# Graph attention plus MLP: attention masks by two routes, four mask slots, paired row sums

## The diff under test

Steps go in pairs p = (2p, 2p+1). The even step of a pair still takes the route over ACT and DVE, but ACT now makes the sign (`Sign` with a bias, two instructions); DVE multiplies it by the adjacency and ACT splits it. The masks of the odd step are made by DVE alone, in three `scalar_tensor_tensor`: `mneg` from min(adjacency, threshold) > s in two halves, and `mpos` as (adjacency > 0) - `mneg`. There are four mask slots in place of two. On ACT and DVE the masks of pair p stand ahead of the MLP pieces of pair p-1. TensorE does the features of each step as before, and the row sums of both steps after the features of the odd one. Its order of MLP pieces and the tables of steps are as they were, but for `WEIGHTS_AT`, which now counts pairs. A scale and a threshold for the new signs are worked out before the first block, small tiles are packed together, and the scratch memory of dynamic DMA is set to 1024.

```diff
-RM = 2
+RM = 4
+RS = 2
+NPR = NQ // 2
-WEIGHTS_AT = (0, 1, 3, 5)
+WEIGHTS_AT = (0, 1, 2, 4)
 ...
+            def split_sign(ib, p):
+                q = 2 * p
+                act.wait_ge(signed, ib * NPR + (p + RS + 1))
+                act.wait_ge(masks_free, ib * NQ + (q + 1))
+                src = sign_ring[:, p % RS, :]
+                act.activation(mpos[:, q % RM, :], src, ACT.Relu).then_inc(mask_act, 1)
+                act.activation(mneg[:, q % RM, :], src, ACT.Relu, scale=-1.0).then_inc(mask_act, 1)
 ...
+            def block_act(ib, par, attn, steps, before):
 ...
+                for p in range(NPR):
 ...
+                        if p + 1 < NPR:
+                            sign(ib, par, p + 1)
+                        else:
+                            sign(ib + 1, 1 - par, 0)
+                        split_sign(ib, p)
+                    for q in (2 * p - 2, 2 * p - 1):
+                        if q < 0:
+                            mlp_act(ib - 1, q + NQ, before)
+                        else:
+                            mlp_act(ib, q, steps)
 ...
+            def mask_neg(ib, par, p):
+                q = 2 * p + 1
+                dve.wait_ge(adj_in[q % RA], ib * (16 * NQ // RA) + 16 * (q // RA + 1))
+                dve.wait_ge(masks_free, ib * NQ + (q + 1))
                 for u in range(PAIR):
                     j = PAIR * q + u
+                    cut = slice(u * BLK, (u + 1) * BLK)
+                    dve.scalar_tensor_tensor(out=mneg[:, q % RM, cut], in0=adj_ring[:, q % RA, cut],
+                                             scalar=nu[:, j:j + 1], in1=s_bc[:, par, :],
+                                             op0=ALU.min, op1=ALU.is_gt).then_inc(mask_dve, 1)
+            def mask_pos(ib, p):
+                q = 2 * p + 1
+                dve.wait_ge(mask_dve, ib * (3 * NPR) + (3 * p + 3 * RS + 2))
+                dve.scalar_tensor_tensor(out=mpos[:, q % RM, :], in0=adj_ring[:, q % RA, :], scalar=0.0,
+                                         in1=mneg[:, q % RM, :].bitcast(F32), op0=ALU.is_gt, op1=ALU.subtract
+                                         ).then_inc(mask_dve, 1)
 ...
+            def block_dve(ib, par, attn, steps, before):
 ...
+                    keep_sign(ib, 0)
+                for p in range(NPR):
                     if attn:
+                        mask_neg(ib, par, p)
+                        if p + 1 < NPR:
+                            keep_sign(ib, p + 1)
+                        mask_pos(ib, p)
 ...
+                    for q in (2 * p - 2, 2 * p - 1):
+                        if q < 0:
+                            mlp_dve(ib - 1, q + NQ, before)
+                        else:
+                            mlp_dve(ib, q, steps)
 ...
+            def attention(ib, q):
+                features(ib, q)
+                if q % 2 == 1:
+                    row_sums(ib, q - 1)
+                    row_sums(ib, q)
```

More of the change, by code:

```diff
@@ L22 @@
 SLOPE = 0.2
+GRID = 2.0 ** 24
+TINY = 1e-30
+SPREAD = 4.002
 EPS = 1e-5
@@ L118, in gat_layer @@
         ones = sb("ones", [P, P], F32)
-        negd = sb("negd", [P, NT], F32)
+        nu = sb("nu", [P, NT], F32)
+        nu_bias = sb("nu_bias", [P, NT], F32)
         den_pos = sb("den_pos", [P, NT, 3], BF16)
@@ L127, in gat_layer @@
         stats, mv, rstd = stats_2[:, 0], mv_2[:, 0], rstd_2[:, 0]
-        var_eps = sb("var_eps", [P, TB], F32)
-        minus_half = sb("minus_half", [P, TB], F32)
+        tiles_sb = sb("tiles_sb", [P, 5, TB], F32)
+        var_eps, minus_half, no_nb, den1, rden = [tiles_sb[:, i, :] for i in range(5)]
         KIB = 256
@@ L149, in gat_layer @@
         adj_ring = part(0, 16).bitcast(I32).rearrange("p (r n) -> p r n", r=RA)
-        sign_ring = part(16, 4).bitcast(BF16).rearrange("p (r n) -> p r n", r=RM)
+        sign_ring = part(16, 4).bitcast(BF16).rearrange("p (r n) -> p r n", r=RS)
         s_bc = part(20, 4).rearrange("p (r n) -> p r n", r=2)
@@ L167, in gat_layer @@
         wsb = small[:, 0:KT * FE].rearrange("p (k f) -> p k f", k=KT)
[L168 to L173, removed]
+        spare = small[:, KT * FE:5 * NT]
+        g1, b1, a2 = spare[:, 0:KT], spare[:, KT:2 * KT], spare[0:F, 2 * KT:2 * KT + 2]
+        ln2_sb = sb("ln2_sb", [P, 2 * KT + HT], F32)
+        g2, b2, fc1b = ln2_sb[:, 0:KT], ln2_sb[:, KT:2 * KT], ln2_sb[:, 2 * KT:2 * KT + HT]
         small = small[:, 5 * NT:].rearrange("p (a n) -> p a n", n=NT)
@@ L178, in gat_layer @@
         bd = small[:, 9:11, :]
-        dmax = sb("dmax", [P, 3], F32)
+        dmax = small[:, 4, 0:10]
         warm = sb("warm", [P, 2], F32)
-        no_nb = sb("no_nb", [P, TB], F32)
-        den1 = sb("den1", [P, TB], F32)
-        rden = sb("rden", [P, TB], F32)
         sac_dram = nc.dram_tensor("sac_dram", (3, N), F32, kind="Internal").ap()
@@ L228, in gat_layer @@
         dmax_all = sem("dmax_all")
+        dmax_diag = sem("dmax_diag")
+        scale_chain = sem("scale_chain")
+        u_set = sem("u_set")
+        nu_set = sem("nu_set")
         cols_set = sem("cols_set")
@@ L241, in gat_layer @@
         s_in = [sem("s_in0"), sem("s_in1")]
-        s_free = sem("s_free")
         ac_in = sem("ac_in")
@@ L246, in gat_layer @@
         signed = sem("signed")
-        masks = sem("masks")
+        mask_act = sem("mask_act")
+        mask_dve = sem("mask_dve")
         masks_free = sem("masks_free")
@@ L288, in blocks, with s_loads @@
         def blocks(eng, emit):
-            emit(0, 0, True, ((False, False), (False, False)))
-            emit(1, 1, True, ((False, True), (True, True)))
+            none, back, front, both = (False, False), (True, False), (False, True), (True, True)
+            emit(0, 0, True, (none, none), (none, none))
+            emit(1, 1, True, (front, both), (none, none))
             with eng.Fori(1, NB // 2) as bi:
[L295 to L298, removed]
+                emit(bi * 2, 0, True, (both, both), (both, both))
+                emit(bi * 2 + 1, 1, True, (both, both), (both, both))
+            emit(NB, 0, False, (both, both), (both, both))
+            emit(NB + 1, 1, False, (back, none), (both, both))
+        def s_loads(ib, par):
+            if isinstance(ib, int):
+                return (ib // 2 + 1) * 16
+            return (ib - par) * 8 + 16
         @block.sync
@@ L321, in load_adj @@
             def load_adj(ib, q):
-                sp.wait_ge(signed, ib * NQ + (q + 1))
+                p = q // 2
+                if q % 2 == 0:
+                    sp.wait_ge(signed, ib * NPR + (p + 1))
+                else:
+                    sp.wait_ge(mask_dve, ib * (3 * NPR) + (3 * p + 3))
                 sp.dma_start(adj_ring[:, q % RA, :],
@@ L335, in _, with block_sp @@
                 sp.dma_start(sac_dram[c].rearrange("(t p) -> t p", p=P), sact[:, c, :]).then_inc(sac_out, 16)
-            def block_sp(ib, par, attn, steps):
+            def block_sp(ib, par, attn, steps, before):
                 first = isinstance(ib, int) and ib == 0
@@ L365, in block_sp @@
                                          .broadcast_to([P, BLK])).then_inc(ac_in, 16)
-                        sp.wait_ge(s_free, ib + 1)
+                        sp.wait_ge(sign_made, ib * NPR + RS)
+                        sp.wait_ge(mask_dve, ib * (3 * NPR) + 3 * RS)
                         nxt = (ib + 1) % NB
@@ L421, in _, with block_pool @@
                                fc2_hi[:, 0:HT // 2, :].bitcast(F32), ALU.subtract).then_inc(stage2_read, 1)
-            def block_pool(ib, par, attn, steps):
+            def block_pool(ib, par, attn, steps, before):
                 for half in range(NS):
@@ L453, in _ @@
         def _(act):
-            act.sem_inc(masks, 2 * RM)
+            act.sem_inc(mask_act, RS)
+            act.sem_inc(sign_made, RS)
             act.sem_inc(wh_sb, 4)
@@ L507, in high_weights @@
                     act.copy(wdst[:, tiles, 0:F], full[c][:, tiles, :]).then_inc(hi_copied, 1)
-            def block_act(ib, par, attn, steps):
-                act.activation(warm[:, 1:2], warm[:, 0:1], ACT.Gelu)
[L512 to L517, removed]
-                    if attn:
[L519 to L540, removed]
@@ new lines, in sign @@
+            def sign(ib, par, p):
+                if p == 0:
+                    act.wait_ge(s_in[par], s_loads(ib, par))
+                if isinstance(ib, int) and ib == 0 and p == 0:
+                    act.wait_ge(nu_set, 3)
+                act.wait_ge(mask_act, ib * (2 * NPR) + (2 * p + RS - 2))
+                for u in range(PAIR):
+                    j = 2 * PAIR * p + u
+                    ins = act.activation(sign_ring[:, p % RS, u * BLK:(u + 1) * BLK], s_bc[:, par, :], ACT.Sign,
+                                         bias=nu_bias[:, j:j + 1], scale=GRID)
+                ins.then_inc(sign_made, 1)
@@ new lines, in split_sign, with mlp_act @@
+            def split_sign(ib, p):
[5 more added lines that the diff above has]
```

(149 more changed lines are left out.)

## What the kernel has to compute

```python
h = layernorm(x); Wh = h @ W                              # 8192x64
e = (Wh @ a[:64])[:, None] + (Wh @ a[64:])[None, :]
e = where(e >= 0, e, 0.2 * e)
att = softmax(where(adj > 0, e, -9e15), axis=1)
x = x + (att @ Wh) @ fc_w.T + fc_b
h2 = layernorm(x)
out = x + gelu(h2 @ fc1_w.T + fc1_b) @ fc2_w.T + fc2_b    # hidden width 1024
```

## Baseline

| | |
|---|---|
| median of 3 runs | 1903.68 us (1901.61 to 1910.59) |
| profiled execution, span | 1900.1 us |
| PE busy | 1770.1 us (93%) |
| DVE busy | 1608.9 us (85%) |
| ACT busy | 1305.2 us (69%) |
| POOL busy | 460.2 us (24%) |
| one Gelu instruction, 128x256 (L530) | 464 ns, two for each of 8 pieces of a half |
| one `m_lo` subtraction on POOL (L445) | 844 ns |
| one group of four fc1 products, 128x256 (L949) | 0.48 us from start to start, three groups to a piece |
| one fc2 product, 128x512 (L965) | 0.23 us from start to start, six to a piece |

### Its profile

How to read it: one execution, slowest core, us unless ns; L and a number is a source line. 1 busy time by engine, 2 the same in 40 slices (tenths; PEclk the granted TensorE clock), 3 DMA queues, 4 the chain that set the end, 5 groups by cost and what they waited for, 6 DMA issues and landing times.

```text
span 1900.1 us, 32717 instructions
## 1 busy us (share of the span) xinstructions
PE 1770.1 (93%) x10286; PEld 1253.2 (66%) x10286; DVE 1608.9 (85%) x2404; ACT 1305.2 (69%) x1733; POOL 460.2 (24%) x414
## 2 busy tenths in 40 slices
PE   6978779999989998999999998999989998999998
PEld 6865336666666666766666666666666666666677
DVE  7869898989888998889888998889888988889831
ACT  4546567777767777777767776777767776777732
POOL 1120112222212222222222222222212122222222
PEclk9976689999999999999999999999999999999999
DMA  5515656565655555565556555565646555465510
GB/s 210 201 36 205 216 192 200 184 206 178 206 173 188 181 192 185 172 204 188 206 171 206 173 185 176 181 206 178 210 163 216 174 194 170 169 205 186 185 46 22
DMA packets 96151, 339.02 MB, mean 178 GB/s; under 512 B 11747, under 2 KB 12067, under 8 KB 93926
## 3 DMA queue, kind: packets, MB, share of 16 engines
q1 hardware_dynamic: 95974, 336.82, 52.8%
HBM read 319.90 MB, written 16.88 MB: 177 GB/s over the span
## 4 chain that ended last, share of the span: by engine, by line
issue 62%; POOL 15%; PE 14%; DVE 5%; ACT 2%; DMA 1%; POOLq 0%; SPq 0%; ACTq 0%; DVEq 0%; PEldq 0%
POOL m_lo L445 9%; POOL arena L435 5%; PE bank L848 3%; PE bank L949 3%; PE bank L965 3%; DVE arena L714 1%; PE bank L895 1%; DVE arena L702 1%; PE bank L834 1%; PE bank L896 1%; PE bank L903 1%; DMA arena<-in_adj_tiles 1%; DMA arena<-in_fc_wt 1%; ACT mneg L523 0%; ACT mpos L522 0%
## 5 line engine op out<-in xcount | busy, mean ns | idle before, releaser
L522 ACT ACTIVATE mpos<-arena 128x1024 fp32r<-128x1024 bf16 x512 | 542.3, 1059 | 297.1 <-PE bank L903 152.9
L714 DVE SCALAR_TENSOR_TENSOR arena<-arena 128x1024 bf16<-128x1024 int32 x512 | 674.1, 1317 | 29.6 <-DVE arena L750 4.5
L702 DVE TENSOR_SCALAR arena<-arena,negd 128x512 bf16<-128x512 f32 x1024 | 532.5, 562 | 105.5 <-ACT mneg L523 90.8
L523 ACT ACTIVATE mneg<-arena 128x1024 fp32r<-128x1024 bf16 x512 | 535.6, 1046 | 0.0
L895 PE MATMUL bank<-mpos,wpos 128*128 128x512 f32 x1024 | 458.6, 448 | 53.4 <-ACT mneg L523 28.7
L445 POOL TENSOR_TENSOR m_lo<-arena,m_hi 128x256 fp32r<-128x256 f32 x256 | 215.0, 844 | 927.0 <-ACT m_hi L532 927.0
L896 PE MATMUL bank<-mneg,wneg 128*128 128x512 f32 x1024 | 415.4, 406 | 0.0
L895 PEld LDWEIGHTS bank<-mpos,wpos 128*128 128x128 f32 x1024 | 199.5, 195 | 144.1 <-ACT mneg L523 39.9
L530 ACT ACTIVATE arena<-bank,fc_bias 128x256 f32<-128x256 f32 x256 | 118.7, 464 | 189.1 <-PE bank L949 165.2
L965 PE MATMUL bank<-fc_hi,m_hi 128*128 128x512 f32 x512 | 229.2, 448 | 11.6 <-POOL m_lo L445 10.1
L896 PEld LDWEIGHTS bank<-mneg,wneg 128*128 128x128 f32 x1024 | 200.7, 196 | 43.7 <-issue 14.4
(11 more groups left out here) (112 smaller groups left out, 1854.9 us busy)
## 6 DMA issues: line engine op xcount, KB each, us to landing
arena<-in_adj_tiles SPq DMA_DIRECT2D x512, 512.0 KB, 3.4
xin<-in_x SPq DMA_DIRECT2D x16, 1024.0 KB, 4.9
arena<-in_x SPq DMA_DIRECT2D x32, 512.0 KB, 4.5
out<-arena SPq DMA_DIRECT2D x32, 512.0 KB, 4.9
arena<-sac_dram SPq DMA_DIRECT2D x49, 256.0 KB, 6.9
arena<-in_fc_wt SPq DMA_DIRECT2D x2, 2048.0 KB, 9.8
fcw<-in_fc_wt SPq DMA_DIRECT2D x2, 128.0 KB, 2.8
arena<-in_fc_b SPq DMA_DIRECT2D x1, 256.0 KB, 4.4
```

The costliest lines, as they stand in the source:

```text
L522: act.activation(mpos[:, q % RM, :], src, ACT.Relu, scale=2.0).then_inc(masks, 1)
L523: act.activation(mneg[:, q % RM, :], src, ACT.Relu, scale=-2.0).then_inc(masks, 1)
L702: ins = dve.tensor_scalar(sign_ring[:, q % RM, u * BLK:(u + 1) * BLK], s_bc[:, par, :], negd[:, j:j + 1], 0.5, ALU.is_ge, ALU.subtract)
L714: dve.scalar_tensor_tensor(out=sign_ring[:, q % RM, :], in0=adj_ring[:, q % RA, :], scalar=0.0, in1=sign_ring[:, q % RM, :], op0=ALU.is_gt ...
```

## A guess before measuring

TensorE, busy 93% of the span, was taken to bound the steady blocks. New waits of 420 us, less about 65 for row sums and 130 for waits that vanish or are covered, gave plus 225: 2130 us, range 2010 to 2230.

## Measured

Change in run time: +24.0%.

The changed kernel takes 2362.55 us (2359.94 to 2368.16), the kernel before 1903.74 us: 1.240 times as long (95% interval 1.236 to 1.244), 459 us slower.

What follows compares the result with a forecast made beforehand.

Steps and rivals of the forecast that it cites:

- The mechanism of the new waits: Masks of pair p+1 wait until TensorE begins pair p; MLP pieces needed during p come behind them; 420 us of new waits.
- the old waits said to vanish: Today's waits in the kernel before that vanish or are covered after the change: about 130 us taken off.
- Size of the new waits: TensorE's new waits: 160 us at step 12, 155 us behind Relu for Gelu, 105 us at block starts and step 5.
- Row sums: On TensorE, a second set right behind the first costs about 0.23, not 0.42 us; 50 to 75 us saved over 256 pairs.
- Neither engine is the limit, so less work on them ends little: Masks a pair fall from about 4.7 to 4.0 us on DVE, 4.2 to about 3.4 on ACT; this ends little.

## Looking back

### Why the prediction was right in direction and too small

The forecast was slower, at 2130 us (2010 to 2230); measured were 2362.55 us. The mechanism of the new waits was right; one term of the sum, the old waits said to vanish, was far too large, and another, the clock, was left out.

- **Main cause, right.** The change puts the MLP pieces of a pair on ACT and DVE behind the masks of the next pair, and those masks wait for slots that TensorE frees only as it begins the pair whose pieces it then needs. With the pieces put back behind the masks of their own pair, and all else of the change kept, the kernel took 1953.65 us: 409 of the 459 us come with this place, the lower clock behind its waits included (over nine blocks the granted clock is 0.98 before, 0.92 with the change and 0.98 again with the pieces put back). In the kernel before, a shift of the pieces by one step alone made 1906 into 2071 us.
- **Size of the new waits, nearly right.** The forecast counted 420 us, 28 us a block: 5.2 us at step 12 of each half for normalised rows (its three terms, 4.0, 0.69 and 0.77 us, make 5.5), 1.7 us for the Gelu at steps 7 and 10, 4 us at a block's start for the epilogue (DVE's pieces that finish the sums of the block before), 3 us at step 5. The trace has 24.7 us a block; single waits are up to 4.9 us at step 12 (4.3 in the mean of 20), up to 1.9 us for the Gelu, up to 3.8 us at a block's start and 2.8 us at step 5.
- **The step that failed: 130 us taken off for the waits of the kernel before that vanish.** No row stood behind this figure. It is as large as TensorE's whole idle time before (1900.1 less 1770.1 us), but some 80 us of that lie in the first 656 us, ahead of the steady blocks. TensorE's waits in ten steady blocks of the trace before, apart from the one that shows no releaser, were 1.8 us a block, so about 30 us in all, and that one (22.5 us in ten blocks) stays at 24.5 us. With 30 in place of 130 the same sum gives about 2230 us, the upper end of the range.
- **The term left out: the clock.** After the 4.85 us of idling the granted clock over the next 6.63 us was 0.54, so mostly at 1.2 and not 2.4 GHz, and a run of 0.23 us products went at 0.43 us. With 38 filler products in that wait, as long as before, the clock stayed at 1.00 and the kernel took 2319.83 us: 43 us are the clock behind this one wait. The Trainium skill's page "TensorE: Matmul & The Clock Gate" (part 1, on the HAM clock gate) says that half rate is the array's default and that activity lifts it; the trace agrees, with 0.54 behind an idle TensorE and 1.00 behind a busy one. The whole cost is larger: in nine blocks the trace has TensorE busy at the lower level for 2.6 us a block before and 19.2 after. At 0.43 in place of 0.23 us a product that is about 1.2 and 8.9 us lost, 7.7 us a block or some 115 us over 15 blocks, an estimate. With this and 30 in place of 130 the sum comes to about 2345 us, near what was measured, though with the waits at 28 and not 24.7 us a block.
- **Row sums: nearly right for TensorE, wrong as a whole.** 50 to 75 us were credited for running the row sums of a pair's two steps one behind the other. Two sets now follow each other by 0.23 us, and a pair takes 1.11 in place of 1.30 us (worked out under the hardware below), 49 us over 256 pairs. But with single row sums in the changed kernel it was 55 us faster, 2307.1 us: the even step's slots are freed earlier, and TensorE's waits for the Gelu's low part fall from 61.8 to 15.2 us in ten blocks.
- **"Neither engine is the limit, so less work on them ends little": right.** DVE gave up 244 us and ACT 172 us of work, and with the order put back the kernel was still 47 us slower than before.

A balance of the 29.4 us that a steady block takes longer: over nine blocks TensorE's idle time grew from 39.3 to 247.5 us, 23.1 us a block, and its busy time on the same 5239 products by 6.3 us a block. The row sums take 3.0 us off (0.19 us times 16 pairs), so the other products took 9.3 us more, and the clock makes about 7.7 of these by the estimate above. The remaining 1.6 us, the slower first products behind each wait perhaps among them, were not told apart. Nor was the share of ACT's and of DVE's order.

### What to carry to other kernels

When work is moved ahead in an engine's list, ask what it waits for: work that waits for a free buffer brings that wait to everything behind it. For each piece behind it, find the moment the buffer is freed and the moment the piece is needed; here both were the same, and the whole time of the masks came onto TensorE. Count as savings only waits that the trace of the kernel before names, and price an idle TensorE also by the clock at which it goes on.

### What the runs showed of the hardware

- A wait of TensorE of 4.85 us was followed by 6.63 us at a granted clock of 0.54; 38 products that nobody reads, put into the wait, made the kernel 43 us faster.
- A set of row sums, four products on narrow tiles, costs 0.23 us behind another set, as much as a feature product; the switch from full products to it and back costs 0.19 us more. Timeline of PE, kernel after (the first line is two products, 0.23 us apart):

```profile
1228.46 0.62 PE L977 MATMUL bank<-mpos,wpos 128*128 128x512 f32 x2
1229.01 0.39 PE L987 MATMUL bank<-mpos,den_pos 128*3 128x512 bf16 x2
...
1229.24 0.39 PE L987 MATMUL bank<-mpos,den_pos 128*3 128x512 bf16 x2
...
1229.57 0.74 PE L1039 MATMUL bank<-h_hi,fc_hi 128*128 128x256 f32 x4
```

  The last feature product starts at about 1228.69 us, so it is 0.32 us to the first set, 0.23 us to the second and 0.33 us to the next product, 0.88 us in all; with 0.23 us behind the even step's features, which now have no row sums, a pair takes 1.11 us, against 2 x 0.65 us before.
- POOL's subtraction `m_lo`, the Gelu's low part, took 1123 ns in the mean of the run after and 844 ns before. Of the 256 in the run after, the 133 that ran while DVE stood idle took 0.73 us in the mean, the 83 that began during `mask_pos` 1.51 us, and the 26 that began during `keep_sign` 2.08 us, up to 2.47; both instructions read two tensors in SBUF. The Trainium skill's page "GPSIMD Engine Reference" (section Specifications) names contention with DVE instructions that have two SBUF inputs; the trace agrees for subtractions that begin while such an instruction runs. Those that had begun first were not held up: with single row sums in the changed kernel, 58 during which `mask_neg`, also with two SBUF inputs, began took 0.73 us. TensorE waited 50 times for a subtraction in ten blocks of the run after; what these took beyond 0.73 us makes about 24 of the 61.8 us, an estimate with their starts left as they were.
